# Value projections ahead of the maximum's spread, and score columns by transposes, in a graph network of four layers

**Profile.** The page is one execution under the profiler, slowest core; times in us unless marked ns, Lnnn a source line. Parts: engine busy times, 40 slices in busy tenths (PEclk is TensorE's granted clock), DMA queues, the critical chain, the costliest instruction groups (busy, mean ns, idle before and its releaser), DMA issues.

```text
span 5874.5 us, 141415 instructions
## 1 busy us (share of the span) xinstructions
PE 5057.5 (86%) x58432; PEld 3924.8 (67%) x58432; DVE 4840.1 (82%) x9555; ACT 3755.3 (64%) x5937; POOL 641.4 (11%) x506
## 2 busy tenths in 40 slices
PE   7979799797997979979799796997979889698896
PEld 4767577675776757757577575776757767577675
DVE  6788887888878888788797887978889787897877
ACT  5567575675756757656576566765667656675655
POOL 0110101102011020110201102001020010100101
PEclk9989899898998989989899898998989989899998
DMA  2110111101111011110111101112011120111100
GB/s 86 37 44 23 66 37 38 51 16 66 37 38 51 16 66 37 38 54 13 66 37 38 57 10 66 37 38 62 5 66 38 38 65 4 63 38 45 58 22 17
DMA packets 124977, 247.59 MB, mean 42 GB/s; under 512 B 23089, under 2 KB 58545, under 8 KB 124337
## 3 DMA queue, kind: packets, MB, share of 16 engines
q1 hardware_dynamic: 122496, 237.59, 12.8%
q10 hardware_dynamic: 1840, 0.96, 0.1%
HBM read 154.05 MB, written 17.30 MB: 29 GB/s over the span
## 4 chain that ended last, share of the span: by engine, by line
PE 72%; DVE 20%; issue 5%; ACT 2%; POOL 1%; DMA 0%; SPq 0%; DVEq 0%; ACTq 0%
PE pair L768 17%; PE pair L787 9%; PE pair L716 8%; PE pair L1004 8%; PE pair L757 7%; PE pair L917 5%; PE pair L938 4%; DVE stats L324 3%; DVE wide L1219 3%; PE pair L805 2%; DVE wide L1227 2%; PE pair L389 2%; PE pair L380 2%; PE pair L855 2%; PE pair L857 2%
## 5 line engine op out<-in xcount | busy, mean ns | idle before, releaser
L1051 DVE CUSTOM_DVE_ANT_0 zbuf<-pair,maskN 128x1024 f32<-128x1024 f32 x1024 | 1252.6, 1223 | 103.6 <-PE pair L757 88.0
L538 ACT ACTIVATE pbuf<-zbuf,nmax 128x1024 f32<-128x1024 f32 x1024 | 1169.5, 1142 | 97.4 <-DVE nmax L1051 97.4
L768 PE MATMUL pair<-identF,pbuf 128*128 128x128 f32 x8192 | 1110.4, 279 | 20.5 <-DVE wide L1060 20.5
L768 PEld LDWEIGHTS pair<-identF,pbuf 128*128 128x128 f32 x8192 | 888.4, 141 | 212.5 <-issue 183.7
L547 ACT ACTIVATE wide<-pair 128x512 f32<-128x512 f32 x1024 | 611.1, 597 | 448.5 <-PE pair L768 422.0
L629 ACT ACTIVATE zbuf<-headpairs,theta 128x1024 bf16<-128x1024 f32 x768 | 823.9, 1148 | 18.7 <-DVE wide L1227 16.9
L1060 DVE COPY wide<-pair 128x512 f32<-128x512 f32 x1024 | 706.8, 690 | 124.5 <-PE pair L768 103.2
L938 PE MATMUL pair<-adjN,wide 128*128 128x66 f16 x8192 | 570.6, 197 | 201.8 <-DVE wide L1227 172.4
L354 POOL TENSOR_TENSOR rstd<-vareps,nhalf 128x2 f32<-128x2 f32 x320 | 253.0, 791 | 4459.9 <-DVE vareps L330 4459.9
L938 PEld LDWEIGHTS pair<-adjN,wide 128*128 128x128 f16 x8192 | 536.8, 100 | 234.6 <-issue 107.3
L787 PE MATMUL pair<-wide,V 128*32 128x128 f32 x16384 | 643.1, 278 | 0.7
(11 more groups left out here) (158 smaller groups left out, 8208.8 us busy)
## 6 DMA issues: line engine op xcount, KB each, us to landing
headpairs<-in_adj SPq DMA_DIRECT2D x128, 512.0 KB, 8.0
headpairs<-adjT SPq DMA_DIRECT2D x1024, 64.0 KB, 2.0
headpairs<-s_rows SPq DMA_DIRECT2D x128, 512.0 KB, 7.4
qkparts<-in_x SPq DMA_DIRECT2D x16, 1024.0 KB, 5.5
out<-x SPq DMA_DIRECT2D x64, 256.0 KB, 2.8
w<-in_L_gnn_W SPq DMA_DIRECT2D x2, 256.0 KB, 8.7
s_rows<-qkparts SPq DMA_DIRECT2D x16, 32.0 KB
wq<-in_L_gnn_Wq SPq DMA_DIRECT2D x1, 256.0 KB, 4.8
```

The lines of the kernel that those rows point to most:

```text
L538: nc.scalar.activation(pbuf[:, u % 3, :], zbuf[:, u % 3, :], ACT.Exp, bias=nmax[:, u:u + 1], scale=-1.0, accum_out=den[:, HG * g + r:HG * ...
L768: last = nc.tensor.transpose(bank[4 + half][:, q * P:(q + 1) * P], pbuf[:, u % 3, j * P:(j + 1) * P], identF[:, :])
L1051: nc.vector.tensor_tensor_reduce(out=zbuf[:, u % 3, :], in0=pair[u % 2][:, :], in1=maskN[:, it, :], scale=-1.0, scalar=3e38, op0=ALU.add, ...
```

**Timings so far.**

| what | value |
|---|---|
| median of three runs | 5873.01 us (5871.26 to 5876.97) |
| the profiled execution | 5876.31 us, span 5874.5 us |
| TensorE busy | 5057.5 us, 86% of the span |
| VectorE busy | 4840.1 us, 82% |
| ScalarE busy | 3755.3 us, 64% |
| chain that ended last | PE 72%, DVE 20%, issue 5%, ACT 2%, POOL 1% |
| granted TensorE clock, mean | 0.938 of full speed |

**Reference program.**

```python
Wh = (x @ W).reshape(Bx, Nx, H, HEAD_DIM)
s1 = jnp.einsum('bnhd,d->bnh', Wh, a1)
s2 = jnp.einsum('bnhd,d->bnh', Wh, a2)
e = s1[:, :, None, :] + s2[:, None, :, :] + edge_emb[edge_types]
e = jnp.where(e > 0, e, 0.2 * e)
e = jnp.where((adj == 0)[..., None], jnp.float32(-1000000000.0), e)
alpha = jax.nn.softmax(e, axis=2)
h = jnp.einsum('bijh,bjhd->bihd', alpha, Wh).reshape(Bx, Nx, OUT_F)
```

**Modification.** TensorE's order in the head is new: after the first half's score rows and the third pair of transposes it projects the values of pair 0, and after the second half's rows those of pair 1; pairs 2 and 3 stay behind the spread. ScalarE copies all sixteen score rows instead of eight, the first half before it makes `hT` of pairs 2 and 3. The score columns come from transposes of these copied rows into the same `bank[2]`, four tiles before the second half's rows and four after pair 1. The matmuls that made the columns are gone.

```diff
@@ ScalarE
+                    def copy_rows(nh):
+                        act.wait_ge(S["s_rows"], at("s_rows", b, nh + 1))
+                        nc.scalar.activation(s1_rows[:, nh * 512:(nh + 1) * 512], bank[nh][0:2 * H, :], ACT.Copy)\
+                            .then_inc(S["s1_row"], 1)
+
+                    copy_rows(0)
                     hT_pair(act, b, 2, 2, 6)
                     hT_pair(act, b, 2, 3, 7)
-                    for nh in range(NH):
-                        act.wait_ge(S["s_rows"], at("s_rows", b, nh + 1))
-                        nc.scalar.activation(s1_rows[0:H, nh * 512:(nh + 1) * 512], bank[nh][0:H, :], ACT.Copy)\
-                            .then_inc(S["s1_row"], 1)
+                    copy_rows(1)
@@ TensorE
-                    def score_cols(t):
-
-                        for c in range(DT):
-                            last = nc.tensor.matmul(bank[2][:, t * 2 * H:(t + 1) * 2 * H], hT[:, c, t * P:(t + 1) * P],
-                                                    wa2[:, c, :, :].rearrange("p k h -> p (k h)"),
-                                                    start=(c == 0), stop=(c == DT - 1))
+                    def turn_scores(nh):
+
+                        pe.wait_ge(S["s1_row"], at("s1_row", b, nh + 1))
+                        for t in range(nh * NT // 2, (nh + 1) * NT // 2):
+                            last = nc.tensor.transpose(bank[2][:, t * 2 * H:(t + 1) * 2 * H],
+                                                       s1_rows[:, t * P:(t + 1) * P], identF[0:2 * H, 0:2 * H])
                         return last
 
                     pe.wait_ge(S["hT_ready2"], at("hT_ready2", b, NT // 4))
                     pe.wait_ge(S["x_done1"], at("x_done1", b, NT - 1))
                     score_rows(0)
-                    for t in range(NT // 2):
-                        score_cols(t)
                     pe.wait_ge(S["adjT_ready"], at("adjT_ready", b, NT - 1))
                     ln_pair(pe, b, 2, 2, 6)
+                    project_pair(2, 0, w2, S["wh_psum"])
                     pe.wait_ge(S["adjT_ready"], at("adjT_ready", b, NT))
                     ln_pair(pe, b, 2, 3, 7)
-                    pe.wait_ge(S["hT_ready2"], at("hT_ready2", b, NT // 2 - 1))
-                    for t in range(NT // 2, NT - 2):
-                        score_cols(t)
+                    turn_scores(0)
                     pe.wait_ge(S["x_done1"], at("x_done1", b, NT))
                     pe.wait_ge(S["hT_ready2"], at("hT_ready2", b, NT // 2))
                     score_rows(1)
-                    for t in range(NT - 2, NT):
-                        last = score_cols(t)
-                    last.then_inc(S["s_cols"], 1)
+                    project_pair(2, 1, w2, S["wh_psum"])
+                    turn_scores(1).then_inc(S["s_cols"], 1)
 
                     pe.wait_ge(S["gmax_ready"], at("gmax_ready", b, 1))
...
-                    for k in range(NT // 2):
+                    for k in range(2, NT // 2):
                         project_pair(2, k, w2, S["wh_psum"])
```

**Effect.** Run time went down by 1.5%.

The kernel after takes 5789.27 us (median of four runs, 5784.93 to 5790.21), the kernel before 5874.07 us in the runs beside it: 84.8 us less, a ratio of 0.9852 with a 95% interval of 0.9839 to 0.9865. The forecast was 5793 us.

A forecast was written before the change was run, and what follows sets the result against it. TensorE's four value projections behind the spread were taken to set the second attention's head. Moving two ahead was to save 5.0 us in each of 16 batches, 80 us: 5873 to 5793 us, 5772 to 5825 in 8 of 10 cases.

The forecast's parts named there:

- The pairs behind the spread bound the head, and VectorE could weigh earlier: Second attention's head: four value projections start at 2085.16, take 8.80 us; VectorE could begin weighing at about 2087.2.
- The spread's end stays about where it was: Head, ahead of the last pairs: spread's end put at about 2085.1 us, since added work replaces columns and idle time.
- The transposes were taken at about 1 us for eight: Score columns in the head: eight transposes replace 32 column passes, costing about 1 us at the existing ones' pace.
- The two pairs left take 4.4 us at the pace seen or 3.5 at full clock: Behind the spread: two pairs stand instead of four, 4.4 us at the pace of the 8.80, 3.5 at full clock.
- All of it reaches the next batch: Sixteen batches run in series: VectorE's later work shifts along or has room, and the next batch follows.
- The size of the gain, 5.0 us a batch: Head, each batch: last value there 4.4 to 5.4 us earlier; 5.0 us times 16 is 80 us.
- the fallen clock as a danger to the change: Strongest way to slower: all four pairs at 3.46 us, spread delayed about 5 us, 5918 us; slower given 0.05.

**Why the prediction was right, and the term that it sized wrongly.**

The main cause: in the head of the second attention (its opening stretch, once a batch, from the first score rows to the shares, the first product with the adjacency) TensorE had four value projections to do behind the spread of the maximum while VectorE waited, and the change moves two of them into the time ahead of the spread without making the spread later. It ends 10.0 us after the first score rows (median 10.2 before), the last projection ends at 13.7 us instead of 17.3 to 23.0, and the shares begin at 19.96 us instead of 25.49 in the mean of sixteen batches. Of these 5.53 us, 3.61 come from the order and 1.92 from TensorE's clock, which fell in twelve of sixteen heads before. Both halves of the change are needed for that. In the batches where TensorE's granted clock stayed full up to the last projection, the pairs ahead alone (columns still by matmuls) brought 1.3 us a batch, the transposes alone 0.7, both 3.6: the pairs ahead with the matmuls delay the spread by 2.1 us, to 12.3, and the transposes with the pairs behind only end the spread 0.7 us earlier. In times of the whole kernel, 5837.7 us and 5855.5 us against 5789.3 us for both.

Point by point:

- The pairs behind the spread bound the head, and VectorE could weigh earlier: right. After the change VectorE begins 2.0 us after the spread and does not stop until the shares can begin; the last pair comes 0.05 us before VectorE is ready for it. With a third pair moved ahead the kernel was 27.7 us slower (5816.9 us), because nothing behind the spread waited for that pair any more while the spread waited 1.73 us for it.
- The spread's end stays about where it was: right, 10.0 us after the first rows against 10.2 in the batch that the prediction read. The transposes were taken at about 1 us for eight; the four on the chain took 0.36 us, the other four 0.41 us in a wait.
- The two pairs left take 4.4 us at the pace seen or 3.5 at full clock: measured 3.7 us, at the full clock, in every head.
- All of it reaches the next batch: right, 5.45 of the 5.53 us.
- The size of the gain, 5.0 us a batch taken as the middle between two paces: the step that was mis-sized. The mean gain, 5.53 us, lies above both of the paces' figures, 4.4 and 5.4. The forecast read one head and took its slow projections as the pace of the kernel, and it treated the fallen clock as a danger to the change, pricing it at 5918 us. That did not come. The clock was a cost of the kernel before: it fell in twelve of its sixteen heads and cost 1.92 us a head in the mean, about 31 us in all, and after the change it fell in none up to the last projection. So the gain is 3.61 us of order and 1.92 of clock. That the total came near has luck in it: the head that was read gains 5.3 us, close to the mean, while the four heads at full clock gain 3.6 and the slowest 9.3.

That work in the gap ahead of the spread can keep the clock up was shown by a kernel with all four pairs behind the spread and two of them computed a second time, unread, in that gap: the clock held at 1.00 up to the last projection in all sixteen heads, and the kernel took 5843.3 us where the same order without the useless work took 5855.5 us on another chip. With score rows, transposes and waits alone in the gap, the clock fell in eight of sixteen heads; in one of them it stood at 0.63 and then at 0.50, which is 1.2 of 2.4 GHz, before the pairs began. How much work it takes is open: with one pair ahead of the spread the clock fell in eleven heads.

The Trainium skill, "TensorE: Matmul & The Clock Gate", Part 1, says that the clock is gated by how busy the engine has been recently. In its table of states the same part of the Trainium skill's page has 1.2 GHz for the idle state and 2.4 GHz for the busy one. The rows of this case agree with the two levels, a score-row matmul taking 592 ns where the clock holds and up to 1061 ns where it falls. The busy time of a profile does not tell which it will be: in one head of the kernel before, TensorE was busy for 4.70 of 4.95 us at a granted clock of 1.00, and the next two stretches ran at 0.75 and 0.57.

**What to carry to other kernels.**

Where one engine has to finish a chain of small steps before a broadcast, look for large work behind the broadcast that needs nothing from it, and move just so much of it ahead as fits the waits there: here two of four pairs gained most, one left 39 us of it unwon (about half of that by the clock), and three lost 28. Cheapening the small work and moving the large work were worth more together than the sum of each here (3.6 us a batch against 1.3 and 0.7), since the first makes the room for the second. Read the same stage in every batch and not in one, with its granted clock beside it: a stage of waits can pay a second time in the clock of what follows it.

**What the runs showed of the hardware.**

- The same head of the same kernel, with the same instructions ahead of it, ran its projections at either clock: with one pair ahead, the three pairs behind the spread took 5.39 us in one head and 7.08 us in another.
- With 16 more matmul instructions a batch, all of them useless, the kernel with all pairs behind the spread was 12 us faster than without them (8 us by the heads of the traces), since its clock held up to the last projection, although its spread ended 0.6 us later in each batch.
- Four 16 x 128 transposes in float32 took 0.36 us of TensorE's chain, where the matmuls that make the same columns took 1.69 us.
